# Attention steps of a gated cross-attention block: normalisations moved from VectorE to ScalarE, and work moved between the eight steps of a batch

## The chip, the cores and the metric

One core of one Trainium2 chip runs the whole program. The metric is the device time of one execution in microseconds (us), as the median of several runs. TensorE, VectorE, ScalarE and GpSimd (in the profile PE, DVE, ACT and POOL) each work through an instruction list of their own in order, and semaphores tie the lists together. SyncE (SP) issues most of the DMAs.

## The reference

Sixteen sequences of 256 tokens and 256 features attend, with 16 heads of 64, to a context of 77 rows each. A routed feed-forward layer of 8 experts, two per token, follows. Both results are added to the input through a tanh gate.

```python
def _layernorm(x, axis=-1, eps=1e-05):
    m = jnp.mean(x, axis=axis, keepdims=True)
    v = jnp.var(x, axis=axis, keepdims=True)
    return (x - m) / jnp.sqrt(v + eps)
...
        q_in = _layer_norm(query_sequences, ln_g, ln_b)     # likewise k_in, v_in from the context
        q = (q_in @ Wq + bq)...  # k, v the same way; q and k then turned by _rope
        scores = jnp.einsum('bhqd,bhkd->bhqk', q, k) * (1.0 / np.sqrt(D_Q))
        scores = jnp.where(valid[:, None, None, :], scores, -jnp.inf)
        attn = jax.nn.softmax(scores, axis=-1)
        out = jnp.einsum('bhqk,bhkd->bhqd', attn, v)
        return out @ Wo + bo
...
        gate_logits = jnp.einsum('ble,en->bln', x, gate_kernel)
        top_k_weights, top_k_indices = jax.lax.top_k(gate_logits, TOP_K)
        ...  # softmax over the two; silu(x @ w0) * (x @ w1) @ wo of the chosen experts, weighted
    x = x + jnp.tanh(g_xattn[0]) * _L0_xattn_ref(_layernorm(x, axis=-1), ctx_1024, ctx_1024, _lenS2, ...)
    x = x + jnp.tanh(g_ffn[0]) * _L0_ffn_ref(_layernorm(x, axis=-1), ...)
```

## The kernel before, in words

The program has two stages. The **attention stage** goes over the 16 sequences (batches b) and cuts each into eight steps j = 0 to 7, one per group of four heads and half of the tokens. The **expert stage** then gathers tokens in tiles of 128 pairs; the diff doesn't touch it.

In every step, each engine does the same core for a pipeline of units, one unit entering per step. TensorE computes the scores of unit j (lines 428 to 434, the mask added by four matmuls of one row), transposes the exponentials of the unit before (442), multiplies by the values two units back (453), transposes the output three units back (464) and multiplies by Wo four units back (474). VectorE takes the row maximum (768), the low halves of the transposed probabilities (774), the reciprocal and the scaling (782, 785) and the low halves of the output (791). ScalarE does the exponentials (628) and the high halves (620, 635).

Behind the core each step holds side work for the next batch or for earlier ones, placed by tables (Q_AT, K_AT, V_AT) and by tests on j: products for queries, keys and values, the rotation of queries and keys (VectorE 804, 820, 825; GpSimd 1066, 1074, 1080), the first normalisation (statistics 869 to 877, power on GpSimd 1109, applied on VectorE 797 and 798), the second normalisation (832 to 837, 1100, applied 845), its transposes (522), the choice of experts (`route_choice`, `route_ranks`, `route_places`) and four indirect DMAs that store each batch's records (1117). GpSimd also makes the low halves of the queries (1092) and of the expert weights (1097). The order within a step is that of the code; no scheduler changes it. Two banks of PSUM, P0 and P1, are handed round in a fixed turn by the dicts P0 and P1 (lines 186, 187). Batches 2 to 13 run in a hardware loop (`Fori`), the others are written out.

Of the kernel before, what the change touches and what calls it, by code (L numbers as in the profile page):

```python
# [16 lines left out]
P = 128  # L17
KC = D // P
T = S // P
HG = 4  # L20
# [26 lines left out]
def flamingo(nc, x, ctx, lens, g_x, g_f, ln_g, ln_b, wq, bq, wk, bk, wv, bv, wo, bo, gate, w0, w1, wo2, const, out):  # L47
# [5 lines left out]
    with stack:  # L53
# [3 lines left out]
        def sem(name):  # L57
# [29 lines left out]
        maskr = sb("maskr", [1, B, SK], bf16)  # L87
# [21 lines left out]
        xres, xn2 = sb("xres", [P, T, D], f32), sb("xn2", [P, T, D], f32)  # L109
        st2, mv2 = sb("st2", [P, T, 6], f32), sb("mv2", [P, T, 2], f32)  # L110
# [18 lines left out]
              for w in (woh, wol) for r in range(2)]  # L129
# [18 lines left out]
                 "ln1 ln1_pow xn_done ln2 ln2_pow xn2_done "  # L148
# [4 lines left out]
                 "route1 route2 edelta wsplit wsplit_hi "  # L153
# [21 lines left out]
        X_AT, C_AT = (1, 1), (2, 1)  # L175

# [96 lines left out]
        NORM0, LAST = ((-2, U - 1), (-1, 0)), U - 1  # L273
# [143 lines left out]
        def tensor_step(pe, b, j):  # L417

            if has(b):
                n, g, t = units(b, j), j // T, j % T  # L420
                dst = bS[j % 2][:, 0:GW]
                wait(pe, "exp_done", n - 1)
                if t == 0:
                    wait(pe, "q_ready", b * G + g + 1)
                    wait(pe, "k_placed", (b * 2 + g // 2 + 1) * HG * 16)
                cols = slice(t * P, (t + 1) * P)
                mrow = maskr[0:1, b, :] if isinstance(b, int) else maskr[0:1, bass.ds(b, 1), :].squeeze(1)
                for a in range(2):
                    last = mm3(pe, dst, qh[:, g, a, cols], ql[:, g, a, cols], kh[:, g // 2, g % 2, a, :], kl[:, g // 2, g % 2, a, :],
                               a == 0, False, check=False)  # L430
# [35 lines left out]

            bb, jj = lag(b, j, 4)
# [11 lines left out]
            if j == 0 and has(b - 2):  # L479
                wait(pe, "p1_free", turn(P1, "G", b, -2))  # L480
                for t in range(T):
# [34 lines left out]

            if j == 6 and has(b - 1):
                wait(pe, "p1_free", turn(P1, "X2", b, -1))
                wait(pe, "xn2_done", b * T)
                for t in range(T):  # L520
                    for k in range(KC):
                        last = nc.tensor.transpose(bP1[:, (t * KC + k) * P:(t * KC + k + 1) * P], xn2[:, t, k * P:(k + 1) * P], ident)
                last.then_inc(s["p1_full"], 1)

# [41 lines left out]
        def _(pe):  # L566
# [28 lines left out]
            pe.wait_ge(s["zeroed"], 7)  # L595
# [18 lines left out]
        def scalar_step(act, b, j):  # L614
# [21 lines left out]
            if j in (1, 3, 5) and has(b):  # L636

                i = j // 2
                wait(act, "w_in", b * 48 + 48)
                nc.scalar.activation(expert(i, b, 0), stage[:, i, :], ACT.Copy).then_inc(s["wsplit_hi"], 1)  # L640
            if j == 3 and has(b - 2):
                wait(act, "route1", (b - 1) * NR1)
# [32 lines left out]
            for half, rel in due(b, j, K_AT):  # L675
# [3 lines left out]
                wait(act, "kt2_done", (c * 2 + half) * 2)  # L679
# [5 lines left out]
            for g, rel in due(b, j, Q_AT):  # L685
# [3 lines left out]
                wait(act, "qt2_done", (c * G + g) * 2)  # L689
# [4 lines left out]
            if j == 6 and has(b - 1):  # L694
                wait(act, "p1_full", turn(P1, "X2", b, -1) + 1)
                nc.scalar.activation(x2T[:, :, :, :].rearrange("p t k q -> p (t k q)"), bP1[:, :], ACT.Copy).then_inc(s["p1_free"], 1)
# [26 lines left out]
        def _(act):  # L723

            act.wait_ge(s["scales_ready"], 1)
# [22 lines left out]
            run_steps(act, scalar_step, (LOOP0, 0))  # L748
# [13 lines left out]
        def vector_step(dve, b, j):  # L762
# [8 lines left out]
            if has(bb):  # L771
# [3 lines left out]
                                pTh[:, jj % 2, :, :].rearrange("p h q -> p (h q)"), ALU.subtract).then_inc(s["pT_lo"], 1)  # L775
            bb, jj = lag(b, j, 2)
# [84 lines left out]
            if j == 6 and has(b - 2):  # L861
                route_places(dve, b)
# [353 lines left out]
```

## Time and profile before

| | |
|---|---|
| median of 3 runs | 995.47 us (990.75 to 998.76) |
| the profiled execution: its time, and the span of its instructions | 997.12 us, 995.3 us |
| attention stage: first row maximum, last row maximum (line 768) | 43.36 us, 629.06 us |
| first gather of the expert stage (line 1125) | 662.98 us |
| busy share of the span: PE, DVE, ACT, POOL | 90%, 70%, 56%, 65% |
| mean granted TensorE clock | 0.971 |

A row of a timeline gives the start, the duration, the engine, the source line, the operation, what it writes and reads, and in brackets how long the engine was idle before it and who ended that. The duration of an instruction holds its fixed latency too, so the time that it takes from its engine is the distance to the next row's start. Shares over the whole span mix the two stages, which have different limits.

### The profile page before, as it was taken

Reading aid. Unit: us, or ns where it says so; the run is one execution under the profiler, and the core shown is the slowest. Engines: PE = TensorE matmul, PEld = TensorE weight load, DVE = VectorE, ACT = ScalarE, POOL = GpSimd, SP = SyncE. Lnnn points to the kernel's source line nnn. Section 1 sums busy time; section 2 is a strip of 40 time slices with the busy share of each in tenths; the row PEclk is TensorE's granted clock in tenths of the full one; section 3 lists DMA queues with packets and bytes.
Section 4 is the critical chain, followed back from the end, with each engine's and each line's share of the span. In section 5 each row is a group of like instructions: output and inputs, shape, how many; then the busy total and the mean of one; then the engine's idle time right before and its main releaser. Section 6 shows DMA issues by size and latency. Waiting matters only on the chain. (4 is left out here: it accounts for less than half of the span.)

```text
span 995.3 us, 27704 instructions
## 1 busy us (share of the span) xinstructions
PE 897.0 (90%) x8371; PEld 663.4 (67%) x8407; DVE 700.2 (70%) x1802; ACT 553.2 (56%) x1575; POOL 651.4 (65%) x731
## 2 busy tenths in 40 slices
PE   6999999999999999999999999619999999999991
PEld 6678877777777777777777777505555666556661
DVE  6668899999999999999999997624433444334430
ACT  3467766766666666667667666304444444444440
POOL 2756757867767767767768766443676666667652
PEclk9899999999999999999999999859999999999995
DMA  6212222221222212212212212115879777987782
GB/s 223 64 26 77 62 61 61 59 63 58 59 58 63 59 48 72 59 41 80 59 35 85 59 22 75 44 32 97 113 132 115 131 127 123 116 125 127 123 117 33
DMA packets 169463, 79.23 MB, mean 80 GB/s; under 512 B 129674, under 2 KB 162146, under 8 KB 169410
## 3 DMA queue, kind: packets, MB, share of 16 engines
q1 hardware_dynamic: 153730, 59.87, 26.4%
q0 software_dynamic: 15680, 18.69, 13.1%
q8 instruction: 28, 0.46, 0.2%
q14 instruction: 25, 0.20, 0.1%
HBM read 36.57 MB, written 18.29 MB: 55 GB/s over the span
## 5 line engine op out<-in xcount | busy, mean ns | idle before, releaser
L628 ACT ACTIVATE e<-bank,nmx 128x77 f32<-128x77 f32 x512 | 124.1, 329 | 145.4 <-DVE nmx L768 145.4
L1137 POOL DMA_INDIRECT out_dram<-wql,pair x71 | 114.1, 1607 | 68.9 <-issue 46.4
L1080 POOL TENSOR_TENSOR qt<-qs,cst 128x256 f32<-128x256 f32 x128 | 97.1, 778 | 56.7 <-DVE tok L926 30.9
L1092 POOL TENSOR_TENSOR ql<-qp,qh 128x512 bf16<-128x512 f32 x64 | 81.8, 1279 | 67.2 <-ACT qh L653 66.9
L442 PE MATMUL bank<-cst,e 128*77 128x128 f32 x512 | 84.7, 288 | 16.4 <-ACT e L628 16.4
L1125 POOL DMA_INDIRECT wkh<-xn_rows,pair x71 | 72.9, 1027 | 38.4 <-issue 20.1
L774 DVE TENSOR_TENSOR pTl<-bank,pTh 77x512 bf16<-77x512 f32 x128 | 86.8, 678 | 15.3 <-ACT pTh L620 15.2
L620 ACT ACTIVATE pTh<-bank 77x512 f16<-77x512 f32 x128 | 77.0, 602 | 36.1 <-PE bank L442 35.9
L388 PE MATMUL bank<-kbd,qh 128*128 128x308 f16 x256 | 76.1, 297 | 4.5 <-DMA kbd<-kst 3.2
L1117 POOL DMA_INDIRECT pair_list<-rec,adr x64 | 64.5, 1009 | 23.5 <-issue 15.3
L390 PE MATMUL bank<-kbd,ql 128*128 128x308 f16 x256 | 75.6, 295 | 0.0
L389 PE MATMUL bank<-kbd,qh 128*128 128x308 bf16 x256 | 75.5, 295 | 0.0
L442 PEld LDWEIGHTS bank<-cst,e 128*77 128x77 f32 x512 | 55.2, 146 | 26.4 <-ACT e L628 20.1
L388 PE MATMUL bank<-woh,oTh 128*128 128x256 f16 x256 | 69.7, 272 | 2.9 <-DVE xres L810 2.6
L390 PE MATMUL bank<-xTh,wql 128*128 128x256 f16 x256 | 71.5, 279 | 0.0
L389 PE MATMUL bank<-xTl,wqh 128*128 128x256 bf16 x256 | 71.5, 279 | 0.0
L388 PE MATMUL bank<-xTh,wqh 128*128 128x256 f16 x256 | 71.4, 279 | 0.0
L390 PE MATMUL bank<-woh,oTl 128*128 128x256 f16 x256 | 69.8, 273 | 0.0
L389 PE MATMUL bank<-wol,oTh 128*128 128x256 bf16 x256 | 69.8, 272 | 0.0
L791 DVE TENSOR_TENSOR oTl<-bank,oTh 128x256 bf16<-128x256 f32 x128 | 54.0, 422 | 16.1 <-ACT oTh L635 15.2
L714 ACT ACTIVATE wql<-bank,pair 128x256 f32<-128x256 f32 x71 | 33.6, 473 | 57.1 <-PE bank L390 57.1
L768 DVE TENSOR_REDUCE nmx<-bank 128x4 f32<-128x308 f32 x128 | 60.0, 469 | 7.0 <-PE bank L432 7.0
(215 smaller groups left out, 3071.2 us busy)
## 6 DMA issues: line engine op xcount, KB each, us to landing
stage<-in_L_ffn_w_kernel_dram SPq DMA_DIRECT2D x32, 256.0 KB, 3.3
kbd<-kst SPq DMA_DIRECT2D x128, 38.5 KB, 2.2
xin<-in_x_dram SPq DMA_DIRECT2D x16, 256.0 KB
stage<-in_L_ffn_wo_kernel_dram SPq DMA_DIRECT2D x16, 256.0 KB, 4.3
xres<-in_x_dram SPq DMA_DIRECT2D x16, 256.0 KB
out_dram<-xres SPq DMA_DIRECT2D x16, 256.0 KB, 2.2
xn_rows<-xn SPq DMA_DIRECT2D x16, 256.0 KB
cin<-in_ctx_dram SPq DMA_DIRECT2D x16, 77.0 KB
```

The lines of the kernel that those rows point to most:

```text
L388: nc.tensor.matmul(out_ap, lh, rh, start=first, stop=False, skip_group_check=not check)
L389: nc.tensor.matmul(out_ap, lh, rl, start=False, stop=False, skip_group_check=not check)
L390: return nc.tensor.matmul(out_ap, ll, rh, start=False, stop=last, skip_group_check=not check)
L442: last = nc.tensor.transpose(bT[0:SK, h * P:(h + 1) * P], e[:, jj % 2, h * SK:(h + 1) * SK], ident)
L620: nc.scalar.activation(pTh[:, jj % 2, :, :].rearrange("p h q -> p (h q)"), bT[0:SK, :], ACT.Copy).then_inc(s["pT_hi"], 1)
L628: last = nc.scalar.activation(e[:, j % 2, cols], bS[j % 2][:, cols], ACT.Exp, bias=nmx[:, j % 2, h:h + 1])
L774: V.tensor_tensor(pTl[:, jj % 2, :, :].rearrange("p h q -> p (h q)"), bT[0:SK, :], pTh[:, jj % 2, :, :].rearrange("p h q -> p (h q)"), ALU ...
L1080: Q.tensor_tensor(qt2[:, a, :], qs[:, 1 - a, :], cst[:, col:col + S], ALU.mult).then_inc(s["qt2_done"], 1)
L1092: Q.tensor_tensor(ql[:, g, :, :], qp[:, :, :], qh[:, g, :, :], ALU.subtract).then_inc(s["q_ready"], 1)
L1117: nc.gpsimd.indirect_dma_start(list_dram.ap(), bass.IndirectOffsetOnAxis(adr[:, i:i + 1], 0), rec[:, i, :], None).then_inc(s["list_out"], 16)
L1125: Q.indirect_dma_start(xg[:, kk % 4, :], None, xn_dram.ap(), bass.IndirectOffsetOnAxis(pair[:, kk, 0:1], 0)).then_inc(s[f"gathered{kk % 4} ...
L1137: Q.indirect_dma_start(out, bass.IndirectOffsetOnAxis(pair[:, kk, 0:1], 0), yw[:, kk % 4, :], None, compute_op=ALU.add).then_inc(s[f"scatt ...
```

## The change

- The first normalisation (x and the context) and the second are applied by ScalarE as scale times x plus shift. VectorE only forms the shift, minus mean times reciprocal deviation, in one small instruction each: `nb` in step 0, behind the core, and `nb2` in step 6, within the core.
- The second normalisation's statistics go from step 4 to 5; its transposes go from the end of step 6 in bank P1 to the middle of step 7 in bank P0.
- The one-hot part of the expert choice goes from step 2 to 3, the context's statistics from step 7 to 6.
- The mask is added by one matmul over 128 rows ahead of the scores, in place of four of one row behind them.
- GpSimd's pairs of half-size multiplications for the rotation become one instruction each, and its powers stand at the head of steps 0 and 6. The four record stores of a batch, all in step 7 before, go one each to steps 7, 0, 1 and 2. The low halves of the expert weights go from steps 2, 4, 6 to 3, 6, 6, and their high halves on ScalarE from 1, 3, 5 to 2, 4, 5.
- Batch 2 is written out as well; the loop runs from 3.

```diff
+        HI_AT, LO_AT, RECORDS_AT = (2, 4, 5), (3, 6, 6), {7: (0,), 0: (1,), 1: (2,), 2: (3,)}
...
-        P0 = {"Q3": 0, "Tx": 1, "Q0": 1, "Q1": 1, "Q2": 1}
-        P1 = {"G": -2, "V1": 0, "Tc": 1, "K0": 1, "R": -2, "V0": 1, "X2": -1, "K1": 1}
-        LOOP0, LOOP1 = 2, B - 2
+        P0 = {"Q3": 0, "Tx": 1, "Q0": 1, "Q1": 1, "Q2": 1, "X2": -1}
+        P1 = {"G": -2, "V1": 0, "Tc": 1, "K0": 1, "R": -2, "V0": 1, "K1": 1}
+        LOOP0, LOOP1 = 3, B - 2
...
                 wait(pe, "exp_done", n - 1)
+                mrow = maskr[:, b, :] if isinstance(b, int) else maskr[:, bass.ds(b, 1), :].squeeze(1)
+                nc.tensor.matmul(dst, ones[:, :], mrow.unsqueeze(1).broadcast_to([P, HG, SK]), start=True, stop=False,
+                                 skip_group_check=True)
...
-                for h in range(HG):
-                    last = nc.tensor.matmul(dst[:, h * SK:(h + 1) * SK], ones[0:1, :], mrow, start=False, stop=True,
-                                            skip_group_check=True)
...
+            if j == 7 and has(b - 1):
+                wait(pe, "p0_free", turn(P0, "X2", b, -1))
+                wait(pe, "xn2_done", b * T)
+                for t in range(T):
+                    for k in range(KC):
+                        last = nc.tensor.transpose(bP0[:, (t * KC + k) * P:(t * KC + k + 1) * P], xn2[:, t, k * P:(k + 1) * P], ident)
+                last.then_inc(s["p0_full"], 1)
...
+            if j == 6 and has(b - 1):
+
+                wait(act, "ln2_shift", b)
+                wait(act, "xn_out", (b - 1) * 16)
...
+                for t in range(T):
+                    nc.scalar.activation(xn2[:, t, :], xres[:, t, :], ACT.Identity, bias=nb2[:, t:t + 1],
+                                         scale=rstd2[:, t:t + 1]).then_inc(s["xn2_done"], 1)
...
+            if j == 0 and has(b + 1):
+
+                wait(act, "ln1_shift", b + 2)
+                for t in range(T):
+                    nc.scalar.activation(xin[:, t, :], xin[:, t, :], ACT.Identity, bias=nb[:, t:t + 1], scale=rstd[:, t:t + 1]).then_inc(s["xn_done"], 1)
+                nc.scalar.activation(cin[0:SK, :], cin[0:SK, :], ACT.Identity, bias=nb[0:SK, 2:3], scale=rstd[0:SK, 2:3]).then_inc(s["xn_done"], 1)
...
+            if j == 6 and has(b - 1):
+                c = b - 1
+                wait(dve, "ln2_pow", b)
+                wait(dve, "xn2_done", c * T)
+                V.scalar_tensor_tensor(nb2[:, :], mv2[:, :, 0], -1.0, rstd2[:, :], ALU.mult, ALU.mult).then_inc(s["ln2_shift"], 1)
...
-                wait(dve, "ln1_pow", (b + 2) * 2)
-                for t in range(T):
-                    V.tensor_scalar(xin[:, t, :], xin[:, t, :], mv[:, t, 0:1], rstd[:, t:t + 1], ALU.subtract, ALU.mult).then_inc(s["xn_done"], 1)
-                V.tensor_scalar(cin[0:SK, :], cin[0:SK, :], mv[0:SK, 2, 0:1], rstd[0:SK, 2:3], ALU.subtract, ALU.mult).then_inc(s["xn_done"], 1)
+                wait(dve, "ln1_pow", b + 2)
+                wait(dve, "xn_done", (b + 1) * 3)
+                V.scalar_tensor_tensor(nb[:, :], mv[:, :, 0], -1.0, rstd[:, :], ALU.mult, ALU.mult).then_inc(s["ln1_shift"], 1)
...
+            if j == 3 and has(b - 2):
+                route_onehot(dve, b)
...
-                for t in range(T):
-                    V.tensor_scalar(xn2[:, t, :], xres[:, t, :], mv2[:, t, 0:1], rstd2[:, t:t + 1], ALU.subtract, ALU.mult).then_inc(s["xn2_done"], 1)
...
+            if j == 0 and has(b + 1):
+                c = b + 1
+                wait(pool, "ln1", (c + 1) * NLN1)
+                Q.tensor_tensor(rstd[:, :], vv[:, :], mhalf[:, :], ALU.pow).then_inc(s["ln1_pow"], 1)
+            if j == 6 and has(b - 1):
+                wait(pool, "ln2", b * NLN2)
+                Q.tensor_tensor(rstd2[:, :], vv2[:, :], mhalf[:, 0:T], ALU.pow).then_inc(s["ln2_pow"], 1)
...
-                for a, col in ((0, C_SINN), (1, C_SIN)):
-                    Q.tensor_tensor(qt2[:, a, :], qs[:, 1 - a, :], cst[:, col:col + S], ALU.mult).then_inc(s["qt2_done"], 1)
+                Q.tensor_tensor(qt2[:, :, :], qs[:, ::-1, :], sines, ALU.mult).then_inc(s["qt2_done"], 1)
```

On VectorE, from the end of step 7 into step 0 of the next batch (vv the variance, xin and cin the inputs that are normalised in place, kt and qp of the rotation), the kernel before has

```order
L876 TENSOR_SCALAR vv<-mv 128x2
L877 TENSOR_SCALAR vv<-mv 77x1
...
L791 TENSOR_TENSOR oTl<-bank,oTh 128x256
L797 TENSOR_SCALAR xin<-xin,mv,rstd 128x256 x2
L798 TENSOR_SCALAR cin<-cin,mv,rstd 77x256
L804 TENSOR_TENSOR kt<-ks,cst 128x308
```

and the changed one

```order
L893 TENSOR_SCALAR vv<-mv 128x2
L894 TENSOR_SCALAR vv<-mv 77x1
...
L813 TENSOR_TENSOR oTl<-bank,oTh 128x256
L819 SCALAR_TENSOR_TENSOR nb<-mv,rstd 128x3
L825 TENSOR_TENSOR kt<-ks,cst 128x308
```

Three wide instructions give way to one of three columns.

On GpSimd, the work of steps 4 to 7 in the loop (w1l and w2l are low halves of expert weights, rstd the power, pair_list the record store, ql and kst the low halves of queries and keys) stands before as

```order
L1074 TENSOR_TENSOR kp<-kt 128x308
L1097 TENSOR_TENSOR w1l<-stage,w1h 128x512
L1100 TENSOR_TENSOR rstd<-vv,mhalf 128x2
L1080 TENSOR_TENSOR qt<-qs,cst 128x256 x2
L1092 TENSOR_TENSOR ql<-qp,qh 128x512
L1105 TENSOR_TENSOR kst<-kp,kst 128x308
L1097 TENSOR_TENSOR w2l<-stage,w2h 128x512
L1080 TENSOR_TENSOR qt<-qs,cst 128x256 x2
L1117 DMA pair_list<-rec,adr 33792x2 x2
L1092 TENSOR_TENSOR ql<-qp,qh 128x512
L1117 DMA pair_list<-rec,adr 33792x2 x2
```

and now, from the power of step 6 to the record store that ends step 7, as

```order
L1097 TENSOR_TENSOR rstd<-vv,mhalf 128x2
L1131 TENSOR_TENSOR w1l<-stage,w1h 128x512
...
L1131 TENSOR_TENSOR w2l<-stage,w2h 128x512
...
L1115 TENSOR_TENSOR qt<-qs,cst 128x512
...
L1127 TENSOR_TENSOR ql<-qp,qh 128x512
L1145 DMA pair_list<-rec,adr 33792x2
```

The power leaves step 4, where w1l stood ahead of it, for the head of step 6, where w1l and w2l follow it at once; ql of step 7 now has no store ahead of it.

## Rows read from the trace of the kernel before

**Rows 1.** The page: busy time by engine, and busy tenths in 40 slices.

```profile
PE 897.0 (90%) x8371; PEld 663.4 (67%) x8407; DVE 700.2 (70%) x1802; ACT 553.2 (56%) x1575; POOL 651.4 (65%) x731
...
PE   6999999999999999999999999619999999999991
...
DVE  6668899999999999999999997624433444334430
```

**Rows 2.** Busy time by stretch: stretch, its length, each engine's busy us and instructions.

```profile
300.00:400.00 100.00, 94.80 (x1069) 75.54 (x1068) 93.23 (x255) 66.69 (x210) 74.18 (x87) 1.00 0.21 58
```

**Rows 3.** Timeline of VectorE, 300 to 345 us.

```profile
301.55 0.46 DVE L768 TENSOR_REDUCE nmx<-bank 128x4 f32<-128x308 f32 x1
...
305.82 0.46 DVE L768 TENSOR_REDUCE nmx<-bank 128x4 f32<-128x308 f32 x1
...
313.61 0.62 DVE L886 TENSOR_TENSOR dlt<-v 128x2 f32<-128x2 f32 x1
...
322.99 1.69 DVE L820 TENSOR_TENSOR qp<-qt 128x512 f32<-128x512 f32 x1
...
328.49 1.56 DVE L845 TENSOR_SCALAR xn<-xres,mv,rstd 128x256 f32<-128x256 f32 x2
329.97 0.68 DVE L853 TENSOR_TENSOR vl<-bank,vh 77x512 bf16<-77x512 f32 x1
...
333.58 0.16 DVE L922 SCALAR_TENSOR_TENSOR adr<-idxf,rk 128x4 int32<-128x4 f32 x1
...
338.03 1.28 DVE L876 TENSOR_SCALAR vv<-mv 128x2 f32<-128x2 f32 x1
...
339.28 0.46 DVE L768 TENSOR_REDUCE nmx<-bank 128x4 f32<-128x308 f32 x1
...
341.47 0.84 DVE L797 TENSOR_SCALAR xin<-xin,mv,rstd 128x256 f32<-128x256 f32 x2
...
342.56 0.47 DVE L804 TENSOR_TENSOR kt<-ks,cst 128x308 f32<-128x308 f32 x1
```

**Rows 4.** Timeline of GpSimd, 300 to 340 us.

```profile
312.60 1.61 POOL L1097 TENSOR_TENSOR w0l<-stage,w0h 128x512 f32 x1
...
322.96 1.16 POOL L1097 TENSOR_TENSOR w1l<-stage,w1h 128x512 f32 x1
325.90 0.72 POOL L1100 TENSOR_TENSOR rstd<-vv,mhalf 128x2 f32<-128x2 f32 x1 [1.78 <-DVE vv L837]
326.60 1.41 POOL L1080 TENSOR_TENSOR qt<-qs,cst 128x256 f32<-128x256 f32 x2
...
337.12 0.96 POOL L1117 DMA_INDIRECT pair_list<-rec,adr  x1 [0.30 <-issue]
338.10 1.17 POOL L1092 TENSOR_TENSOR ql<-qp,qh 128x512 bf16<-128x512 f32 x1
```

**Rows 5.** Timeline of TensorE around the mask of one step.

```profile
302.89 0.29 PE L389 MATMUL bank<-kbd,qh 128*128 128x308 bf16 x1
303.02 0.29 PE L390 MATMUL bank<-kbd,ql 128*128 128x308 f16 x1
303.25 0.31 PE L432 MATMUL bank<-maskr,ones 1*128 x4
303.49 0.66 PE L442 MATMUL bank<-cst,e 128*77 128x128 f32 x4
```

**Rows 6.** Timeline of ScalarE, end of step 0 and start of step 1.

```profile
303.30 0.88 ACT L691 ACTIVATE qs<-bank,bqc 128x256 f32<-128x256 f32 x2
304.19 0.59 ACT L620 ACTIVATE pTh<-bank 77x512 f16<-77x512 f32 x1
```

**Rows 7.** One line's instructions: count, shortest/median/longest ns, first and last start.

```profile
L820 DVE TENSOR_TENSOR qp<-qt x64: 674/683/1695, 30.7 to 613.2; 128x512 f32<-128x512 f32 x64
L886 DVE TENSOR_TENSOR dlt<-v x16: 160/616/629, 126.2 to 645.9; 128x2 f32<-128x2 f32 x16
L876 DVE TENSOR_SCALAR vv<-mv x16: 169/1275/1455, 5.9 to 564.3; 128x2 f32<-128x2 f32 x16
```

More of the change, by code:

```diff
@@ L480, in tensor_step @@
                 wait(pe, "p1_free", turn(P1, "G", b, -2))
+                wait(pe, "p0_free", turn(P0, "X2", b - 1, -1) + 1)
                 for t in range(T):
@@ L678, in scalar_step @@
                 wait(act, "kt1_done", c * 2 + half)
-                wait(act, "kt2_done", (c * 2 + half) * 2)
+                wait(act, "kt2_done", c * 2 + half)
                 for i in range(4):
@@ L826, in vector_step @@
                                 ALU.mult).then_inc(s["qt1_done"], 1)
-            if j == 4 and has(b - 1):
+            if j == 5 and has(b - 1):
                 c = b - 1
@@ L837, in vector_step @@
                 V.tensor_scalar(vv2[:, :], mv2[:, :, 1], EPS, None, ALU.add).then_inc(s["ln2"], 1)
-            if j == 5 and has(b - 1):
-                c = b - 1
-                wait(dve, "ln2_pow", b)
-                wait(dve, "xn_out", c * 16)
-                if has(b - 2):
-                    wait(dve, "p1_full", turn(P1, "X2", b, -2) + 1)
-                for t in range(T):
-                    V.tensor_scalar(xn2[:, t, :], xres[:, t, :], mv2[:, t, 0:1], rstd2[:, t:t + 1], ALU.subtract, ALU.mult).then_inc(s["xn2_done"], 1)
             for _, rel in due(b, j, (X_AT,)):
@@ L1053, in _, with records_due @@
             run_tiles(dve, vector_tile)
+        sines = cst[:, C_SINN:C_SINN + 2 * S].rearrange("p (a s) -> p a s", a=2)
+        def records_due(b, j):
+            if j == 7 and has(b - 2):
+                return tuple(range(T * TOPK)) if isinstance(b, int) and b >= B else RECORDS_AT[7]
+            if j in (0, 1, 2) and has(b - 3) and not (isinstance(b, int) and b - 1 >= B):
+                return RECORDS_AT[j]
+            return ()
         def gpsimd_step(pool, b, j):
             Q = nc.gpsimd
-            if j == 7 and has(b - 2):
-                wait(pool, "route2", (b - 1) * NR2)
+            if j == 0 and has(b + 1):
[5 more added lines that the diff above has]
+                Q.tensor_tensor(rstd2[:, :], vv2[:, :], mhalf[:, 0:T], ALU.pow).then_inc(s["ln2_pow"], 1)
             for half, rel in due(b, j, K_AT, 1):
@@ L1071, in gpsimd_step @@
                 wait(pool, "kt1_done", c * 2 + half + 1)
-                wait(pool, "kt2_done", (c * 2 + half + 1) * 2)
+                wait(pool, "kt2_done", c * 2 + half + 1)
                 wait(pool, "k_lo", c * 2 + half)
@@ L1105, in gpsimd_step @@
                 Q.tensor_tensor(kcl[:, :, :, :], kp[:, :, :, :], kch[:, :, :, :], ALU.subtract).then_inc(s["k_lo"], 1)
[L1106 to L1112 removed]
+            if rows := records_due(b, j):
+                if j == 7 and not due(b, j, Q_AT, 3):
+                    wait(pool, "route2", (b - 1) * NR2)
+                store_records(rows)
         def store_records(which):
```

87 lines of the change are left out of this document (41 added, 46 removed).

## The prediction

> **What bounds the kernel now.** The page comes first [rows 1]: from the sixth to the 24th of the 40 slices TensorE and VectorE are both at 9, in the last part only TensorE is. So the attention stage has two nearly full engines, and the expert stage, which the change doesn't touch, has one. The busy time by stretch puts numbers on the attention stage [rows 2]: in 100 us TensorE is busy 94.8, VectorE 93.2, ScalarE 66.7 and GpSimd 74.2.
>
> Which of the two full engines ends the waits is seen in VectorE's timeline. The row maximum opens a step, and those of step 0 of two batches in a row start at 301.55 and 339.28 [rows 3]: a batch takes 37.73 us. That is 35.2 us of VectorE (0.932 of it) and 35.8 us of TensorE (0.948). TensorE's busy time is that of pipelined matmuls and includes some overlap, so I take VectorE as the engine that sets the pace, with TensorE close behind.
>
> Part of VectorE's time is not work. Three rows show it standing beside GpSimd. The addition for the rotated query takes 0.68 us as a rule, but 1.69 us at 322.99, and ends where GpSimd's w1l, 322.96 to 324.12, plus its own time ends [rows 3, 4, 7]. A two-column subtraction (L886) takes 0.16 us at its shortest and 0.62 at 313.61, inside w0l at 312.60 to 314.21. A two-column addition of epsilon (L876) takes 0.17 at its shortest and 1.28 at 338.03, and ends 0.04 us after ql, 338.10 to 339.27. Such an instruction waits for the end of whatever GpSimd has running. That is 1.01, 0.46 and 1.11 us in one batch, and it depends on what stands beside what, which is just what this change moves.
>
> **The change, part by part, for one batch in the loop.**
>
> *Taken off VectorE.* The first normalisation ran from 341.47 to 342.56, 1.09 us, the second from 328.49 to 329.97, 1.48 us [rows 3]: 2.57 us go. Statistics and one-hot rows only change their step and count nothing in the sum of a batch.
>
> *Waits that lose their cause.* Ahead of ql in step 7 stood two stores of about 1.0 us each with 0.3 us between [rows 4], which pushed ql onto the epsilon of L876. With one store, behind ql, I take 0.9 of its 1.11 us as gone. In step 4 w1l no longer stands beside the rotated query: 1.01 us. In step 2 w0l no longer stands beside the choice of experts: 0.46 us. Together 2.37 us. Bounds: nothing, if another GpSimd instruction takes each place, and all of it.
>
> *The two shifts.* No row shows a scalar_tensor_tensor of this kind beside a GpSimd instruction. The nearest, of four columns, takes 0.16 us with GpSimd idle (L922 at 333.58 [rows 3]), and about 0.1 us of its engine. So 0.2 us for both, and then their waits. GpSimd's power takes 0.72 us, and behind it the list goes straight on to w1l in step 6 and to a product of the keys in step 0. If the shift has to wait for them, it waits up to 1.16 us in step 6, and about as long in step 0 (a product like ql took 1.17) [rows 4]; if it doesn't, nothing. I take 0.5 in step 6, by the nearest row, L886, also two columns with two inputs in SBUF, which lost 0.46 [rows 3, 7], and 0.3 in step 0, where the power should be done before VectorE has gone through its core. The Trainium skill's page "SBUF — State Buffer", section "SBUF: two separate sides", says that VectorE and GpSimd share a pair of ports as an exclusive lock, held for a whole instruction, which a VectorE instruction with two SBUF inputs takes too, against a GpSimd instruction that reads SBUF. The trace agrees for L886. By that rule nb2 would meet all of w1l, since both are let go by the same power and GpSimd is nearer to it; the gain would be 0.66 us a batch smaller, some 8 us in all, and the time 972.
>
> *Moved work that meets other work.* w0l is now beside the rotation in step 3, w2l beside the rotated query in step 6, and stores push GpSimd's addition to the residual in step 2 towards VectorE's rotated query. Each can cost nothing, or as much as w1l did at 322.99, 1.01 us. I take 0.4 each, less than half, since each must be met at random: 1.2 us.
>
> *ScalarE.* Two activations of 256 columns took 0.88 us [rows 6], so 0.44 each. Five more are 2.2 us on an engine busy 25.2 us (0.667 of 37.73): 27.4, below the others. They sit in its list, though. In step 0 the three for x and context (1.3 us) come behind the queries' eviction, which ended at 304.19, and ahead of pTh (0.59 us), which VectorE's second instruction of step 1 needs. pTh would end at about 306.1. VectorE's step 0 lasted 4.27 us, 301.55 to 305.82 [rows 3]; less 1.09 and with the shift it would end near 305.1, and want pTh 0.4 us later, at 305.5. So some 0.5 us of new waiting, between nothing (step 0 may end later) and 0.9. In step 6 the activations wait for nb2, and TensorE's transposes of step 7 wait for them; TensorE works up to a step ahead there, so I count nothing. Without that lead they would cost their 0.88 us.
>
> *TensorE.* The mask took from the end of the last score matmul to the next transposition: 303.02 to 303.49 is 0.47 us, less that matmul's own 0.13 (the one before it started at 302.89), so 0.34 [rows 5]. One matmul of 308 columns instead is 0.13. That is 0.21 us in each of eight steps, 1.7 a batch, and leaves TensorE at 35.8 - 1.7 = 34.1 us.
>
> *GpSimd.* The two half-size products take 1.41 us; one of full size should be nearer to 1.17 [rows 4]. Four times 0.24 us is hidden as long as VectorE sets the pace; GpSimd is busy 28.0 us of a batch. The stores' and weights' moves change no count.
>
> **The sum.** For a batch: -2.57 - 2.37 + 0.2 + 0.8 + 1.2 + 0.5 = -2.2 us, so 35.5 us, above TensorE's 34.1. The loop before ran 12 batches: 26.4 us. The batches 0, 1, 14 and 15 lack part of the side work; I take 1.4 us each (bounds 0 and 2.2), 5.6 us. Start and end of the stage are chains of latency, where 2 x 0.44 us on ScalarE and a shift of 0.2 replace two normalisations of VectorE: half a microsecond lost once, and the mask's gain in the first steps about makes up for it. Together 32 us. Against the profiled execution, 997.1, that is 965; this execution lies 1.6 us above the median of the runs, so against the median, 995.5, I predict **964 us**. Shifting three of the undecided waits by half to either side moves a batch by 1.0 us, so this case alone spans 950 to 978.
>
> **The rivals.**
>
> 1. *The waits vanish and TensorE becomes the bound.* For it: TensorE already has 0.948 of the time. Against it: GpSimd stays busy for three quarters of a batch, so VectorE will keep meeting it. Then a batch takes 34.1 us: 12 x 3.6 + 5.6 = 49 us, **946 us**.
> 2. *The gain is given back.* The steps are not made level: step 3 gets the one-hot rows on top of the rotation, step 0 of TensorE stays long, and two engines near full with one step of lead between them wait for each other in turn; every moved GpSimd instruction finds a new partner. For it: that the waits before were 2.6 us of a batch. Net 0.5 us a batch is left (0 to 1): about 8 us, **987 us** (980 to 995).
> 3. *Slower: VectorE waits for GpSimd's power.* nb2 stands inside the core of step 6, so whatever delays it delays the reciprocal, the scaling, TensorE's transposition and Wo product, all behind it. If GpSimd comes to step 6 with one ql still to do, nb2 waits 1.17 + 0.72 + 1.16 = 3.05 us; if it comes to step 0 with a store left, nb waits 0.3 + 0.96 + 0.72 + 1.17 = 3.15 [rows 4]. The sum holds 0.8 for both; the change turns into a loss above 3.0 us for the two, and both in full give +3.2 us a batch, or 38 us. Against it: at 325.90 GpSimd had been idle for 1.78 us before the power [rows 4], and step 7 is relieved of three stores. Between break-even and full, **1015 us** (1006 to 1034).
>
> **How the numbers follow.** Forecast 0.58, rival 1 0.14, rival 2 0.17, rival 3 0.11. About 1% (10 us) is what a measurement can tell from no change. Faster by over 1% (below 985.5) are the forecast, rival 1 and a small part of rival 2: 0.75. Within 1%: the rest of rival 2, 0.14. Slower: rival 3, 0.11. From 942 to 992 us the range takes in the forecast with its own span, nearly all of rival 1 and most of rival 2, and leaves out rival 3.
>
> **What would show it.** Row maxima of step 0 should be 35.5 us apart in the loop. L876's successor should be near 0.2 us, the rotated query of step 4 near 0.7. nb2 should show 0.2 to 1.2 us, and an idle time for a late power ahead of it would speak for rival 3. ScalarE's pTh of step 1 should have VectorE waiting for it for about half a microsecond. The mask should be one matmul of some 0.13 us, and TensorE's busy share should rise while its busy time per batch falls to 34 us. If the loop's period is down by 2 us and the total isn't, the expert stage or the ends have moved, which nothing here foresees. The prediction is wrong at its root if TensorE's waits, not VectorE's, were setting the pace: then the period falls by about the mask's 1.7 us and VectorE's idle time grows instead.

## The result and the profile after

The changed kernel takes **959.46 us** (958.22 to 961.73, 4 runs) against 995.98 us of the kernel before in the same comparison (990.75 to 998.76, 4 runs): ratio 0.9642, 95% interval 0.9597 to 0.9687. The forecast was 964 us, with a range from 942 to 992. The profiled execution took 958.22 us, 38.9 less than the 997.12 of the one before; its mean granted TensorE clock was 0.974 (0.971 before). Two executions that took about three times as long as all others, one of the kernel before (3125.31 us) and one of the run with the context later (2966.04 us), are left out of the times below.

| us | before | after | difference |
|---|---|---|---|
| a batch in the loop (row maximum of step 0 to the next) | 37.73 | 35.08 | -2.65 |
| first row maximum | 43.36 | 42.92 | -0.44 |
| last row maximum | 629.06 | 596.48 | -32.6 |
| last row maximum to first gather | 33.9 | 31.9 | -2.0 |
| first gather to the end of the span | 332.3 | 327.9 | -4.4 |

So 32.6 of 38.9 us came from the attention stage, and all but 0.4 of these from the batches. The profile by stretch answers to [rows 2]:

```profile
300.00:400.00 100.00, 95.23 (x1087) 80.25 (x1086) 91.16 (x273) 79.05 (x243) 74.35 (x71) 1.00 0.24 66
```

TensorE's share (first figure) rose from 94.8 to 95.2, VectorE's fell from 93.2 to 91.2, ScalarE's (fourth) rose from 66.7 to 79.1. For a batch that is 33.4 us of TensorE, 32.0 of VectorE and 27.7 of ScalarE.

VectorE's timeline of one batch, rows that answer to [rows 3]:

```profile
288.64 0.48 DVE L785 TENSOR_REDUCE nmx<-bank 128x4 f32<-128x308 f32 x1 [0.21 <-issue]
...
290.85 0.43 DVE L819 SCALAR_TENSOR_TENSOR nb<-mv,rstd 128x3 f32<-128x3 f32 x1
...
293.92 0.69 DVE L791 TENSOR_TENSOR pTl<-bank,pTh 77x512 bf16<-77x512 f32 x1 [1.27 <-ACT pTh L621]
...
295.40 0.68 DVE L848 TENSOR_TENSOR qt<-qs,cst 128x512 f32<-128x512 f32 x1
...
303.64 1.07 DVE L918 TENSOR_TENSOR Mh<-oh 128x16 f16<-128x16 f32 x1
...
305.29 1.05 DVE L848 TENSOR_TENSOR qt<-qs,cst 128x512 f32<-128x512 f32 x1
...
309.75 0.68 DVE L843 TENSOR_TENSOR qp<-qt 128x512 f32<-128x512 f32 x1
...
315.90 1.03 DVE L797 SCALAR_TENSOR_TENSOR nb<-mv,rstd 128x2 f32<-128x2 f32 x1
...
323.23 0.24 DVE L893 TENSOR_SCALAR vv<-mv 128x2 f32<-128x2 f32 x1
...
323.73 0.48 DVE L785 TENSOR_REDUCE nmx<-bank 128x4 f32<-128x308 f32 x1 [0.21 <-issue]
```

The normalisations are gone; the rotated query of step 4 (309.75) takes 0.68 us and not 1.69, the epsilon of step 7 (323.23) 0.24 and not 1.28. In their place stand a wait for ScalarE in step 1 (293.92), and four instructions that last too long: both shifts, `Mh` and `qt` of step 3. GpSimd's timeline has what they met, to be set against [rows 4]:

```profile
294.22 1.29 POOL L1115 TENSOR_TENSOR qt<-qs,cst 128x512 f32<-128x512 f32 x1
...
303.52 1.15 POOL L1127 TENSOR_TENSOR ql<-qp,qh 128x512 bf16<-128x512 f32 x1 [0.18 <-ACT qh L666]
304.64 1.15 POOL L1131 TENSOR_TENSOR w0l<-stage,w0h 128x512 f32 x1
...
315.76 1.15 POOL L1131 TENSOR_TENSOR w1l<-stage,w1h 128x512 f32 x1
```

`Mh` (303.64 to 304.71) ends where `ql` ends, `qt` (305.29 to 306.34) half a microsecond behind `w0l`, `nb2` (315.90 to 316.93) at the end of `w1l`. The product at 294.22 is the one to remember: it ends at 295.51, and VectorE's `qt` of step 1 starts at 295.40. ScalarE's timeline of step 1, to be set against [rows 6], and TensorE's around the mask, against [rows 5]:

```profile
291.11 0.84 ACT L704 ACTIVATE qs<-bank,bqc 128x256 f32<-128x256 f32 x2 [0.56 <-PE bank L392]
291.83 1.08 ACT L711 ACTIVATE xin<-xin,nb,rstd 128x256 f32<-128x256 f32 x2
...
293.31 0.58 ACT L621 ACTIVATE pTh<-bank 77x512 f16<-77x512 f32 x1
```

```profile
302.88 0.29 PE L426 MATMUL bank<-maskr,ones 128*128 x1
303.01 0.29 PE L390 MATMUL bank<-kbd,qh 128*128 128x308 f16 x1
```

ScalarE's queries now wait 0.56 us for TensorE, and `pTh` ends 5.25 us into the batch, where before it ended 3.23 us into it. The mask is one matmul of 0.13 us (302.88 to 303.01).

### The profile page after: what moved, and what is told of

Read it like the earlier page. It is cut to its first block and busy times, and to the rows that moved or that the text cites. A ratio compares the mean times of both kernels' runs of the same rounds, so it can differ in the third digit from the quotient of the medians.

```text
span 956.3 us, 27002 instructions
## 1 busy us (share of the span) xinstructions
PE 864.4 (90%) x8022; PEld 659.4 (69%) x8023; DVE 661.6 (69%) x1751; ACT 592.9 (62%) x1655; POOL 634.0 (66%) x622
## 5 line engine op out<-in xcount | busy, mean ns | idle before, releaser
L1127 POOL TENSOR_TENSOR ql<-qp,qh 128x512 bf16<-128x512 f32 x64 | 78.9, 1233 | 70.8 <-ACT qh L666 69.9
L1115 POOL TENSOR_TENSOR qt<-qs,cst 128x512 f32<-128x512 f32 x64 | 83.1, 1298 | 52.9 <-ACT qs L704 41.2
L443 PE MATMUL bank<-cst,e 128*77 128x128 f32 x512 | 77.8, 275 | 2.0 <-ACT e L629 2.0
L443 PEld LDWEIGHTS bank<-cst,e 128*77 128x77 f32 x512 | 62.2, 147 | 9.8 <-ACT e L629 5.6
L390 PE MATMUL bank<-vh,pTh 77*128 77x65 f16 x512 | 60.2, 195 | 7.6 <-DVE o L807 7.6
```

What stands on the lines that cost most here:

```text
L390: nc.tensor.matmul(out_ap, lh, rh, start=first, stop=False, skip_group_check=not check)
L443: last = nc.tensor.transpose(bT[0:SK, h * P:(h + 1) * P], e[:, jj % 2, h * SK:(h + 1) * SK], ident)
L1115: Q.tensor_tensor(qt2[:, :, :], qs[:, ::-1, :], sines, ALU.mult).then_inc(s["qt2_done"], 1)
L1127: Q.tensor_tensor(ql[:, g, :, :], qp[:, :, :], qh[:, g, :, :], ALU.subtract).then_inc(s["q_ready"], 1)
```

## The experiments

The theory: VectorE sets the pace, and a good part of what it gains or loses is how its instructions stand to GpSimd's. The rivals: TensorE and the mask give the gain, or VectorE's waits are independent prices that can be removed one by one. Times and periods; the ratio is to the kernel before on the same chip, whose median was 995.86 in the first four rows, 994.94 in the next four and 990.04 in the last four, so the last four are compared with one another by time and with the rest by ratio and period. The period is that of one batch of the loop near 300 us of the profiled execution; most others of the loop lie within 0.1 us of it, but with the mask alone and the normalisations alone some are 1.0 us shorter.

| run | us | ratio (95%) | period |
|---|---|---|---|
| the change again | 960.77 | 0.9646 (0.9599 to 0.9692) | 35.08 |
| change, old mask | 972.30 | 0.9754 (0.9707 to 0.9801) | 35.76 |
| change, w1l behind the shift | 989.80 | 0.9938 (0.9914 to 0.9961) | 37.84 |
| change, context later | 960.63 | 0.9662 (0.9597 to 0.9728) | 35.08 |
| change, three edits | 986.39 | 0.9904 (0.9874 to 0.9933) | 37.49 |
| before, mask alone | 993.93 | 0.9985 (0.9959 to 1.001) | 37.78 |
| before, normalisations alone | 992.19 | 0.9965 (0.994 to 0.9991) | 37.37 |
| before, GpSimd's moves alone | 985.56 | 0.9894 (0.9846 to 0.9943) | 37.10 |
| change, store later | 956.19 | 0.9657 (0.9629 to 0.9686) | 35.12 |
| change, store and context later | 955.53 | 0.9648 (0.962 to 0.9676) | 34.92 |
| change, w0l earlier | 957.80 | 0.9665 (0.9637 to 0.9693) | 34.72 |
| change, store, context, w0l | 950.58 | 0.9596 (0.9568 to 0.9623) | 34.56 |

### The change again

No edit: the yardstick for the three runs beside it on its chip.

> The changed kernel itself, on the chip of the three that follow. Both theories: 959 us, row maxima of step 0 in the loop 35.1 us apart. What the expert stage differs from the profile of before and from the first profile after tells how far it moves by itself: 332 us from the first gather to the end before, 328 after.

It repeats, in time and in period.

### The parts of the change, one at a time

*The mask, taken back from the changed kernel:*

```diff
-nc.tensor.matmul(dst, ones[:, :], mrow.unsqueeze(1).broadcast_to([P, HG, SK]), start=True, ...)   # ahead of the scores
+for h in range(HG):                                                                               # behind them
+    last = nc.tensor.matmul(dst[:, h * SK:(h + 1) * SK], ones[0:1, :], mrow, start=False, stop=True, ...)
```

> The changed kernel with the mask added as before, by four matmuls of one row behind the scores. Theory (VectorE sets the pace, the mask is a side gain): TensorE's busy time goes from 33.4 to 35.1 us of a batch of 35.1, so it becomes as full as VectorE; the period grows by part of the 1.7 us, 0.2 to 1.1, and the time by 4 to 15 us. Rival (TensorE set the pace all along, the mask is the gain): the period grows by the full 1.7 us to 36.8, the time by 22 us or more.

The period rises by 0.68 us and the time by 11.5, nearly a third of the whole gain; both lie where the theory had them. In VectorE's timeline of this run it is seen in the waits for `pTh` of steps 1 and 3, which in the change were 1.27 us and too short to show as idle time:

```profile
300.13 0.69 DVE L792 TENSOR_TENSOR pTl<-bank,pTh 77x512 bf16<-77x512 f32 x1 [1.44 <-ACT pTh L622]
...
308.39 0.69 DVE L792 TENSOR_TENSOR pTl<-bank,pTh 77x512 bf16<-77x512 f32 x1 [0.61 <-ACT pTh L622]
```

*The mask alone, put into the kernel before* (the same lines the other way round):

> The kernel before with nothing but the new mask. Theory (VectorE sets the pace): TensorE's 1.7 us a batch become idle time, the period stays within 0.3 us of 37.7, the time falls by 0 to 5 us. Rival (TensorE sets the pace): period 36.0, 22 us less.

The same matmul is worth nothing there, as the theory had it: 37.78 against 37.73, and a ratio whose interval includes 1. TensorE's saving counts only once VectorE is ahead of it. The profiled execution, the fastest of ten (985.28 us), showed something more. Most of its batches in the loop take 37.8 us and five 36.7, and the whole difference is one instruction, the rotated query of step 4. Here it is in two batches, VectorE's row ahead of GpSimd's:

```profile
280.98 1.69 DVE L819 TENSOR_TENSOR qp<-qt 128x512 f32<-128x512 f32 x1
...
394.28 0.68 DVE L819 TENSOR_TENSOR qp<-qt 128x512 f32<-128x512 f32 x1
```

```profile
280.96 1.16 POOL L1097 TENSOR_TENSOR w1l<-stage,w1h 128x512 f32 x1
...
394.26 1.71 POOL L1097 TENSOR_TENSOR w1l<-stage,w1h 128x512 f32 x1
```

Both start within 0.02 us of each other each time, GpSimd ahead. In the first batch VectorE waits for all of `w1l`; in the second it is GpSimd that waits, 0.55 us. The Trainium skill's page "SBUF — State Buffer", section "SBUF: two separate sides", says that whichever of the two starts first has the shared ports for its whole instruction, and the other is shut out. The trace agrees that one shuts the other out, in both directions; which of two that start so close together wins, the starts in the profile don't tell. In the kernel before, `qp` of step 4 was over 1.6 us in every batch of the loop but one.

*The normalisations alone, in the kernel before:*

```diff
-V.tensor_scalar(xin[:, t, :], xin[:, t, :], mv[:, t, 0:1], rstd[:, t:t + 1], ALU.subtract, ALU.mult)   # and cin, and xn2 in step 5
+V.scalar_tensor_tensor(nb[:, :], mv[:, :, 0], -1.0, rstd[:, :], ALU.mult, ALU.mult)                     # VectorE, and nb2
+nc.scalar.activation(xin[:, t, :], xin[:, t, :], ACT.Identity, bias=nb[:, t:t + 1], scale=rstd[:, t:t + 1])   # ScalarE, and cin, xn2
```

> The kernel before with nothing but the normalisations applied on ScalarE, VectorE forming the shifts where it applied the norms before (steps 0 and 5). Theory: 2.56 us go from VectorE's batch, 0.2 to 1.3 come back by the shifts and up to 0.9 by a late pTh: period 36.0 to 36.9, 12 to 22 us less. Rival (the gain is GpSimd's moved work; ScalarE's extra 2.3 us in its list give back what VectorE saves): period within 0.4 us of 37.7.

2.57 us leave VectorE, 0.36 are gained: the theory missed, and the rival's period, within 0.4 us of the old one, came. The waits of steps 4 and 7 stay as in [rows 3], and new ones, most of them for ScalarE, take the place of the work. One of them, VectorE's row and ScalarE's two:

```profile
330.18 0.69 DVE L791 TENSOR_TENSOR pTl<-bank,pTh 77x512 bf16<-77x512 f32 x1 [0.73 <-ACT pTh L621]
```

```profile
328.58 1.09 ACT L702 ACTIVATE xn<-xres,nb,rstd 128x256 f32<-128x256 f32 x2
329.56 0.59 ACT L621 ACTIVATE pTh<-bank 77x512 f16<-77x512 f32 x1
```

The moved normalisation stands in ScalarE's list ahead of `pTh`, which VectorE needs next: work taken off VectorE comes back as a wait.

*GpSimd's moves alone, in the kernel before* (weights' lower parts to steps 3, 6 and 6, stores spread over steps 7 to 2, ScalarE's upper parts to 2, 4 and 5, batch 2 written out):

```diff
-if j in (2, 4, 6) and has(b):                  # w0l, w1l, w2l
+for i, at in enumerate((3, 6, 6)): if j == at and has(b): ...
-store_records((0, 1)); ...; store_records((2, 3))     # all in step 7
+RECORDS_AT = {7: (0,), 0: (1,), 1: (2,), 2: (3,)}
```

> The kernel before with nothing but the moved work of GpSimd: stores in steps 7, 0, 1, 2, low halves of the weights in 3, 6, 6, their high halves on ScalarE in 2, 4, 5. Theory (VectorE's waits of 1.1, 1.0 and 0.46 us lose their cause, some new ones come): 1.0 to 2.4 us off a batch, period 35.3 to 36.7, 14 to 32 us less. Rival (the normalisations are the gain, waits only change their place): period within 0.5 us of 37.7.

0.63 us, less than the theory's 1.0 to 2.4 and more than the rival's 0.5. The three named waits, 2.55 us together, are gone, and others have come: in step 6 a cast of the records beside GpSimd's `qt`,

```profile
329.93 0.70 DVE L921 CAST rec<-tok 128x4 int32<-128x4 f32 x1
```

```profile
329.86 1.43 POOL L1086 TENSOR_TENSOR qt<-qs,cst 128x256 f32<-128x256 f32 x2 [0.63 <-DVE qp L821]
```

and `qt` of step 3 and `xin` of step 0 lengthened in the same way. That 2.55 us of waits went and only 0.63 were gained speaks against prices that simply add. The three parts alone give +0.05, -0.36 and -0.63 us a batch, -0.94 in sum; the change gives -2.65, and without its mask -1.97. But the run with the old mask also holds moves that no run tried alone (statistics, one-hot rows and transposes in other steps, GpSimd's pairs made one, its powers at the head of a step). How much of the difference is theirs, and how much comes of the parts standing together, is not separated.

### Taking away the waits that the change left

*w1l held back behind the shift, in step 6:*

```diff
 if j == at and has(b):
+    if i == 1 and has(b - 1):
+        wait(pool, "ln2_shift", b)
     wait(pool, "wsplit_hi", b * 3 + i + 1)
```

> The changed kernel, in which GpSimd starts w1l of step 6 only when VectorE has formed nb2. Theory (nb2 is held up by w1l on the port that the two engines share): nb2 falls from 1.03 us to about 0.16, the period by 0.85 to 34.2 us, the time by 11 us to 948. Rival (VectorE would wait there for TensorE or ScalarE anyway): nb2 gets short, another wait of step 6 or 7 grows by as much, period and time stay within 0.2 us and 3 us.

The miss of the study, by some 40 us. The shift is cured, and the period is 2.76 us longer. VectorE's and GpSimd's rows, step 6 and the next step 1:

```profile
326.68 0.16 DVE L797 SCALAR_TENSOR_TENSOR nb<-mv,rstd 128x2 f32<-128x2 f32 x1
...
328.82 1.02 DVE L940 TENSOR_SCALAR rec<-den,tgf 128x2 f32<-128x2 f32 x1
...
329.83 1.24 DVE L943 SCALAR_TENSOR_TENSOR adr<-idxf,rk 128x4 int32<-128x4 f32 x1
...
342.04 2.99 DVE L848 TENSOR_TENSOR qt<-qs,cst 128x512 f32<-128x512 f32 x1
```

```profile
327.10 1.16 POOL L1133 TENSOR_TENSOR w1l<-stage,w1h 128x512 f32 x1 [0.54 <-DVE nb L797]
...
329.78 1.26 POOL L1115 TENSOR_TENSOR qt<-qs,cst 128x512 f32<-128x512 f32 x1
...
341.36 1.28 POOL L1115 TENSOR_TENSOR qt<-qs,cst 128x512 f32<-128x512 f32 x1
342.59 1.16 POOL L1127 TENSOR_TENSOR ql<-qp,qh 128x512 bf16<-128x512 f32 x1
343.71 0.77 POOL L1138 TENSOR_TENSOR kst<-kp,kst 128x308 bf16<-128x308 f32 x1
```

`nb2` takes 0.16. But `w1l` and `w2l` start half a microsecond later and VectorE comes there about 0.6 us earlier, so the tiny instructions of the records (`rec`, `adr`, some 0.1 us each otherwise) now stand beside `w2l` and GpSimd's `qt`: step 6 takes 5.77 us and not 4.49. In step 1 GpSimd is not late: its `qt` starts 5.56 us into the batch, as in the change. There VectorE is early, by half a microsecond, since ScalarE's queries no longer wait for TensorE (0.04 us and not 0.56) and `pTh` comes that much sooner. So VectorE's `qt` comes inside GpSimd's `qt`, and is not let in when that ends: `ql` and `kst` follow without a gap, and VectorE gets its turn only behind the third, at about 344.5. Step 1 takes 6.82 us and not 5.04. The missing gap alone doesn't explain it. In step 3 of the same batch `w0l` and GpSimd's product of the keys follow without a gap too, and there VectorE does get in between, and the second of the two waits (1.24 us and not 0.77). VectorE's row, then GpSimd's:

```profile
353.92 1.05 DVE L848 TENSOR_TENSOR qt<-qs,cst 128x512 f32<-128x512 f32 x1
```

```profile
353.26 1.16 POOL L1133 TENSOR_TENSOR w0l<-stage,w0h 128x512 f32 x1
354.37 1.24 POOL L1102 TENSOR_TENSOR kt<-ks,cst 128x308 f32<-128x308 f32 x1
```

What decides it stays open.

*The context's activation moved to step 1, behind the exponentials* (TensorE's waits for the inputs follow)*:*

```diff
+if j == 1 and has(b + 1): norm_context()        # cin, behind ScalarE's exponentials
 ...
-nc.scalar.activation(cin[0:SK, :], cin[0:SK, :], ACT.Identity, bias=nb[0:SK, 2:3], scale=rstd[0:SK, 2:3])   # step 0
```

> The changed kernel, in which ScalarE normalises the context (0.5 us) in step 1 behind the exponentials, not in step 0 ahead of pTh. Theory (VectorE's wait of 1.27 us for pTh in step 1 is the three activations ahead of pTh): the wait falls by 0.5 us, the period to 34.6, the time by 6 us to 953. Rival (pTh is late for TensorE's transposes or for the queries' eviction): wait and period stay, 959.

The wait for `pTh` falls by exactly what was moved, and the period by nothing. VectorE's rows of step 1, then GpSimd's:

```profile
293.02 0.69 DVE L798 TENSOR_TENSOR pTl<-bank,pTh 77x512 bf16<-77x512 f32 x1 [0.77 <-ACT pTh L622]
...
294.51 1.16 DVE L855 TENSOR_TENSOR qt<-qs,cst 128x512 f32<-128x512 f32 x1
```

```profile
293.82 1.29 POOL L1122 TENSOR_TENSOR qt<-qs,cst 128x512 f32<-128x512 f32 x1
295.19 1.49 POOL L1134 TENSOR_TENSOR ql<-qp,qh 128x512 bf16<-128x512 f32 x1
```

0.77 and not 1.27, but `qt` now comes while GpSimd's `qt` runs and waits 0.49 us for its end. In the change the longer wait had covered this one. Here there is a gap of 0.08 us between GpSimd's two products, and VectorE's `qt` gets in; now `ql` is the one that waits (1.49 and not 1.16).

*These two together, and w0l moved from step 3 into GpSimd's idle time of step 4:*

```diff
+if j == 4 and has(b):
+    wait(pool, "wsplit_hi", b * 3 + 1)
+    Q.tensor_tensor(expert(0, b, 1), stage[:, 0, :], expert(0, b, 0), ALU.subtract)   # between kt2 and kp
```

> The changed kernel with the shift first, the context later, and w0l moved from the end of step 3 into step 4 between GpSimd's two key products, where GpSimd waits 1.9 us. Theory: 0.85 + 0.5 + 0.4 us off VectorE's batch gives 33.4, but TensorE holds 33.4 us of work, so 33.6 to 34.1 and 943 to 948 us. Rival (the waits only change their place): 955 or more.

It missed for the reason of the run with `w1l` held back: step 6 takes 5.77 us and step 1 6.80. Step 3 alone went as meant, 4.79 and not 5.16.

### Which of the waits of step 1 bounds it

*The second store moved behind GpSimd's `qt` of step 1:*

```diff
-RECORDS_AT = {7: (0,), 0: (1,), 1: (2,), 2: (3,)}
+RECORDS_AT = {7: (0,), 1: (2,), 2: (3,)}
 Q.tensor_tensor(qt2[:, :, :], qs[:, ::-1, :], sines, ALU.mult)
+if j == 1 and has(b - 3): store_records((1,))
```

> The changed kernel with GpSimd's second store of records taken from ahead of its product qt2 of step 1 to behind it. Theory: in step 1 VectorE waits 1.27 us for ScalarE's pTh, and behind that wait stands a second one that it hides: VectorE's qt cannot run while GpSimd's qt2 runs (294.22 to 295.51 in the changed kernel; VectorE's qt started at 295.40). The store (1.04 us) only holds qt2 back; without it qt2 is over before VectorE's qt comes, but the wait for pTh still ends at the same time. So the period stays at 35.1 us and the time at 959 to 962. Rival, that VectorE's step 1 hangs on GpSimd's chain of kp, store and qt2 and on nothing else: the period falls by about 1 us, the time to 945.

The period stays, as the theory had it. The edit does remove an accident of the change: in its fourth batch VectorE's `qt` of step 1 met three GpSimd instructions in a row as in the run with `w1l` held back (in its last two batches too, 2.00 and 3.04 us), and with the store moved it doesn't. Ahead the change's row, then this run's, and then GpSimd's store of this run:

```profile
153.04 3.00 DVE L848 TENSOR_TENSOR qt<-qs,cst 128x512 f32<-128x512 f32 x1
```

```profile
152.18 0.68 DVE L848 TENSOR_TENSOR qt<-qs,cst 128x512 f32<-128x512 f32 x1
```

```profile
151.66 1.06 POOL L1147 DMA_INDIRECT pair_list<-rec,adr  x1 [0.16 <-issue]
```

That batch takes 35.14 and not 37.05 us. With the context moved as well, in the next run, it takes 36.73 again, by other meetings. And VectorE's `qt` runs inside the store at its usual length: this store does not hold it.

*Store and context together:*

> The store behind qt2 of step 1 as in the run before, and the context's activation behind ScalarE's exponentials of step 1, as in the run that moved it alone and changed the period by nothing. Theory: both waits of step 1 are taken away at once, so the half microsecond that pTh comes earlier is now kept: VectorE's qt takes 0.7 us and not 1.16, the period falls by 0.5 us to 34.6, the time to about 952. Rival (TensorE, or something else, sets step 1): the period stays at 35.1 and the time at 960.

The rival held. VectorE's, GpSimd's and ScalarE's rows:

```profile
291.89 0.69 DVE L798 TENSOR_TENSOR pTl<-bank,pTh 77x512 bf16<-77x512 f32 x1 [0.75 <-ACT pTh L622]
...
293.38 0.68 DVE L855 TENSOR_TENSOR qt<-qs,cst 128x512 f32<-128x512 f32 x1
294.50 0.69 DVE L870 TENSOR_TENSOR xTl<-bank,xTh 128x512 bf16<-128x512 f32 x1 [0.44 <-ACT xTh L673]
```

```profile
293.86 0.60 ACT L673 ACTIVATE xTh<-bank 128x512 f16<-128x512 f32 x1
```

The first wait is half a microsecond shorter, the second is gone, and a third appears, of nearly the same size: `xTl` waits 0.44 us for ScalarE's `xTh`. ScalarE works without a break from its queries at 289.57 to `xTh`, and the context, moved behind the exponentials, now stands ahead of `xTh`: in step 1 VectorE is bound by ScalarE's full list, which begins with queries that TensorE hands over late. The period falls by 0.16 us, from a meeting in step 2.

*w0l alone moved to step 4* (the edit shown above):

> The changed kernel with GpSimd's w0l moved from step 3, where VectorE's qt took 0.98 us beside it and not 0.6, into the idle time of step 4 while GpSimd waits for kt1 (1.94 us idle there, w0l takes 1.15). Theory, that a wait of this kind is gone for good when nothing else of GpSimd stands in its place and nothing of GpSimd is made later: the period falls by 0.37 us to 34.7, the time by 6 us to 954. Rival, as in the run that held w1l back: VectorE is earlier against GpSimd by 0.4 us in the steps behind, and meets other work there; period 35.1 or longer, 960 or more.

The period falls by 0.36 us, as expected from a gap that holds the whole instruction. VectorE's `qt` of step 3 and GpSimd's `w0l`:

```profile
303.59 0.68 DVE L848 TENSOR_TENSOR qt<-qs,cst 128x512 f32<-128x512 f32 x1
```

```profile
303.68 1.60 POOL L1106 TENSOR_TENSOR w0l<-stage,w0h 128x512 f32 x1
```

They still meet, but VectorE is first by 0.09 us, and the GpSimd instruction that waits (1.60 and not 1.15) has 1.58 us of idle time behind it. The time, 957.80, is no lower than the 956.19 of the run with the store moved, whose fourth batch is 1.6 us shorter and whose last two batches are shorter too.

*Store, context and w0l:*

> All three of this call together, without holding w1l back in step 6. Theory: the two gains add, 0.5 and 0.37 us a batch: period 34.2, time about 946. TensorE is busy 95.2 of 100 us in the changed kernel, 33.4 us of 35.08, so it leaves 0.8 us. Rival, that TensorE or new meetings with GpSimd take part of it: 34.6 or more, 952 or more.

34.56 us, which is -0.16 - 0.36 from 35.08: these two do add, but not to the 34.2 of the theory. 950.58 us (948.68 to 952.43) is below every run of the three others on that chip (954.08 to 958.3), and the best of the study. The change itself was not run beside it; by the ratios it is at 0.9642 and this one at 0.9596, with intervals that overlap a little.

## Why the prediction was right, and where not

The total came out 4.5 us below the forecast and inside its range; the sum for the batches held, some of its terms did not, and 6.4 of the 38.9 us lie where nothing was forecast. VectorE's ledger of one batch, by the distance from each row to the next:

| term, us a batch | forecast | measured |
|---|---|---|
| normalisations off VectorE | -2.57 | -2.57 |
| waits that lose their cause (vv, qp of step 4, dlt) | -2.37 | -2.49 |
| the two shifts | +1.0 | +1.30 |
| moved work in the three places named | +1.2 | +0.75 |
| meetings in places not named | 0 | -0.50 |
| waits for ScalarE | +0.5 | +0.61 |
| rest, mostly the loop's return | 0 | +0.26 |
| sum | -2.2 | -2.64 |

- *VectorE sets the pace*: held for the kernel before, where the mask alone gave nothing. In the changed kernel the mask is worth 0.68 us, so there TensorE and ScalarE are in the pace as well.
- *Normalisations*: the size was right, the reading was not. The prediction counted 1.48 us of the second one as work. Its first half takes 0.32 us to the next row, its second 1.16, beside GpSimd's `ql`, so some 0.84 us were one more wait for GpSimd, which the prediction's three rows left out. In the kernel before, this line's instructions (shortest, median and longest, in ns) and the row of `ql`:

```profile
L845 DVE TENSOR_SCALAR xn<-xres,mv,rstd x32: 400/410/1396, 103.7 to 641.1; 128x256 f32<-128x256 f32 x32
```

```profile
328.62 1.28 POOL L1092 TENSOR_TENSOR ql<-qp,qh 128x512 bf16<-128x512 f32 x1 [0.61 <-ACT qh L653]
```

- *Waits that lose their cause*: -1.04, -1.01 and -0.44, near the forecast of each.
- *The two shifts* were under-sized. `nb2` was taken at 0.5 us of waiting by the row of `dlt`; it met nearly all of `w1l` (0.95 to the next row), and `nb` the second half of GpSimd's product of the keys (0.35). That left `nb2` some 0.86 us of waiting. The rule of the Trainium skill's page "SBUF — State Buffer", section "SBUF: two separate sides", that one instruction shuts the other out for its whole length, had `nb2` wait for all of `w1l`; the trace agrees, as `nb2` (315.90 to 316.93) ends with `w1l` (316.91). The run that held `w1l` back showed that `w1l` makes the wait, 0.16 without it, and showed also that its price could not be had back in that way.
- *Moved work*: `w0l` beside the rotation cost +0.37 (forecast 0.4), `w2l` beside the rotated query +0.17, that of step 2 +0.20. The step that failed here was to count only the three places that the diff names. `Mh` met `ql` in step 3 (+0.90), while `oh`, `idxf`, `prod` and `qt` of step 1 lost waits that they had before (-1.40). That these came out at a gain was luck, and the runs on `w1l` and on GpSimd's moves alone show how far it can go either way.
- *ScalarE*: the net is near the forecast, its form is not. VectorE's step 0 lasts 3.55 us, which is what was worked out; but `pTh` ends at 5.25 us of the batch and not at 4.55, since the queries' eviction in front of it comes 0.7 us later: it waits 0.56 us for TensorE, which the working had left where it was. So step 1 waits 1.27 us, and waits in step 4 and in front of `oTl` are shorter by 0.46 and 0.36. Part of TensorE's lateness comes from step 6, where the prediction gave TensorE a step's lead and counted nothing. In the changed kernel TensorE idles there twice, for VectorE's scaling, which stands behind `nb2`, and in bank P0 for ScalarE's eviction of the queries, which stands behind the second normalisation:

```profile
282.54 0.19 PE L390 MATMUL bank<-vh,pTh 77*128 77x65 f16 x1 [0.55 <-DVE o L807]
283.90 0.66 PE L473 MATMUL bank<-cst,xn 128*128 128x128 f32 x4 [0.59 <-ACT qs L704]
```

  From there it works without a break to the queries of step 0, at 289.46 to 290.9, which ScalarE takes at 291.11.
- *TensorE*: 33.4 us a batch (forecast 34.1), the mask 0.13 as forecast.
- *The batches at the edges* were over-sized: the four of the forecast (0, 1, 14 and 15) gave 3.8 us and not 5.6, the twelve between 28.4 and not 26.4. Of the twelve, batch 3 gave nothing (37.05 against 36.70): before, its `qp` of step 4 was the one that did not wait, and after, its `qt` of step 1 met three instructions in a row.
- *The ends*: no change was forecast, and two things came. From the last row maximum to the first gather there are 2.0 us less, but 1.3 less when the change ran again (32.6). The expert stage behind it, whose code is the same, takes 4.4 us less; in this study it lay between 330.2 and 335.1 us in the kernel before and those made from it, and between 327.9 and 331.8 in the change and those made from it (331.8 in the fastest kernel). The two overlap, so this part isn't credited to the change, and its cause stays open.
- *The rivals*: that the gain is given back described no version of the change itself, but it is what the single parts and the held-back `w1l` did (-0.36 and -0.63 us; +2.76 on the change). TensorE as the only bound did not come: a batch is 1.7 us above TensorE's busy time. The late power did not come either: of 16 `nb2` one waited 0.8 us for it.

What stays open: which of TensorE and ScalarE would have to give way for step 1 to shorten. Both have an unbroken list ahead of it; whether moving a ScalarE instruction out of steps 0 and 1 altogether, or the context behind `xTh`, would pay was not tried. What the untried moves of the change are worth by themselves stays open too.

## What to carry to other kernels

Before an instruction is moved on one of two engines that shut each other out, write the other engine's timeline beside it for the whole loop and not for the places in the diff: the gain of a removed wait is what remains once every later instruction of both engines has shifted by it. A move into idle time that holds the whole instruction kept its price (0.36 of 0.37 us); a delay of half a microsecond, put on one GpSimd instruction to free VectorE, cost five times as much. And a wait that ends last may cover others of its size: here three stood behind one another in step 1 (`pTh`, GpSimd's product, `xTh`), and shortening the first by half a microsecond and taking away the second left the step as long as it was.

## What the runs showed of the hardware

- One VectorE instruction was held through three GpSimd instructions in a row (2.99 us for 0.68). There was no gap between them, and a gap of 0.08 us in the same place was enough for it to get in; in another step it got in between two that follow without a gap (1.05 us).
- Tiny instructions are held like large ones: a cast of 4 columns took 0.70 us, a scaling of 2 columns 1.02, one with two tensor inputs 1.24, against 0.15 to 0.22.
- Two starts 0.02 us apart, GpSimd's ahead each time, went either way in the same loop, and a batch was 1.0 us shorter or longer for it. Part of the spread between executions of a kernel may come from this; in the run with the mask alone, executions lay between 985 and 998 us.
